# An attention and FFN layer on one core: the prologue rebuilt and the first pair's convolution placed within the FFN

## The chip, the cores and the metric

The kernel runs on one core of a Trainium2 chip. The core has five engines that work side by side: TensorE (PE in the rows, its weight loads PEld), VectorE (DVE), ScalarE (ACT), GpSimd (POOL) and SyncE (SP), which only issues DMAs here. Each has its own instruction queue, worked off in order; engines wait for each other by semaphores. PE writes to PSUM, eight banks of 128 x 512 floats; everything else lies in SBUF. The metric is the device time of one execution in microseconds (us).

## The reference, cut to what matters

```python
xn  = layernorm(x)                               # x: 1024 tokens x 256
a   = rms_norm(xn, rms_w)                        # input of the attention part
q, k, v = split(a @ w_qkv, 3)                    # 32 heads of 64
kb, vb  = (k + k_pos), (v + v_pos)               # in blocks of 64 tokens
ck  = einsum('bhnti,hoit->bhno', kb, kc_w) + kc_b    # 16 compressed keys per head
cv  = einsum('bhnti,hoit->bhno', vb, vc_w) + vc_b    # and values
comp  = softmax(q @ [mem_k, ck].T + mask) @ [mem_v, cv]
local = attention in windows of 128 tokens, each sees its own and the one before
cw  = sigmoid(a @ w_comb + b_comb)               # 3 gates per head and token
out = ((cw0 + cw1) * local + cw2 * comp) @ w_out
h   = gelu(xn @ ternary(w1).T + b1)              # ternary: round(w / mean|w|), clipped to -1, 0, 1
y   = x + out + h @ ternary(w2).T + b2
```

## The kernel before

The 32 heads are worked off as 16 pairs (`NP`), pair p after pair p - 1. Ahead of them stands a prologue with the norms, pair 0's projections and the gates, then the FFN for all tokens, and then the sixteen pairs. In each pair PE projects the next pair's k, v and q and runs its convolution (`conv`, the einsum over blocks), so only pair 0's are in the prologue. Each engine's order is the order of its code; nothing is scheduled for it. The program is straight-line code.

A product that wants more exactness than one float32r product gives is made of three: x is split into a rounded part and its rest (`xr_h`, `xr_l`, with `pw_h`, `pw_l` for the weights), and high by high, high by low and low by high are added up in PSUM. `project` does that for one projection (j) and one half of the tokens: six products of 512 columns.

PE hands its results on through a ring of two PSUM banks (`ring`). `ORDER` lists what passes through it; an item goes to bank 0 or 1 by its place. PE waits until the bank's last item was taken (`emptied`), and the taker waits until the bank is full (`filled`). In the prologue bank 0 is emptied by ScalarE and bank 1 by VectorE.

The prologue in its order, with the lines of the profile:

- VectorE takes statistics of x (`acc`) in eight blocks of 128 tokens (L865), then makes two scales for all eight at once in small steps (L868 to L880), in which ScalarE takes two roots (L711), and writes the normalised x, `xr` (L882).
- PE turns `xr` in four items through the ring, `xr0` to `xr3` (L436). ScalarE (L715, L716) and VectorE (L908, L909) each read a bank twice: as `xr_T` in float32 and as `xr_h`. The rests `xr_l` are made from the two in SBUF, the first half of the tokens by VectorE (L914), the second by GpSimd (L350).
- PE projects k, v, q of pair 0 (L444). VectorE takes the second halves `k1`, `v1`, `q1`; with k1 and v1 it also adds position terms into `kvb`, the convolution's input (L902). GpSimd does that for the first halves (L366). VectorE writes the plain layer norm into `xc` (L917), in the place of `xr`.
- ScalarE sums the absolute values of w1 and w2 (L724), VectorE adds two parts each (L931, `wsum`), and PE spreads the sums over all partitions ahead of q0 (L483); the factor from it makes the weights ternary in two passes over each (L944, L945), and ScalarE casts them (L747).
- PE makes the gates' logits from `xr_T` and `wcomb` in float32 (L491): items `g0`, `g1`.
- PE runs pair 0's convolution in four runs of 32 products (L462), with the turned layer norm, items `xn0` to `xn3` (L436), and the turned v (`v_back`, L453) between them. The turned xn is split like x (L739, L953).
- The FFN: for each half of the tokens (g) eight items `h` (L514), gelu by ScalarE (L757) and a split (L760, L972, L975), then two items `f` (L527), added to `acc` by VectorE (L982).
- GpSimd begins with constants, splits pair 0's weights (L310, L314), then builds masks (L321 to L344), makes its `xr_l`, builds its halves of `kvb`, adds b2 to `acc` (L377) and splits pair 1's weights when q1 is full.
- Behind the FFN PE makes pair 0's first scores (`sims(0, 0, 0)`, L547), VectorE reads them (`scores`, L1000), and ScalarE takes exponentials (L774). In later pairs these first scores are made at the end of the pair before.

Of the kernel before, what the change touches and what calls it, by code (L numbers as in the profile page):

```python
# [18 lines left out]
F32R = mybir.dt.float32r  # L19
# [23 lines left out]
PRO_ITEMS = ([f"xr{j}" for j in range(4)] + ["k0", "k1", "v0", "v1", "q0", "q1", "g0", "g1"]  # L43
             + [f"xn{j}" for j in range(4)] + ["t0", "t1"])
# [10 lines left out]
def layer(nc, inp, rms_w, proj_d, pos_d, conv_d, bias_d, w_comb, b_comb, w_out, w1_d, b1, w2_d, b2, out):  # L55
    with ExitStack() as ctx:
# [46 lines left out]
        ncol = sb("ncol", [P, T, 2])  # L103
        lsum = sb("lsum", [P, T, 2])
# [13 lines left out]
        keeps_w2_T_clear = sb("keeps_w2_T_clear", [P, 96])  # L118
# [16 lines left out]
        wcomb = sb("wcomb", [P, KT, 3 * H])  # L135
        stat = sb("stat", [P, 8, T])
# [11 lines left out]
        mv = sb("mv", [P, T, 2])  # L148


        bank = [ctx.enter_context(nc.psum_tensor(f"bank{n}", [P, 512], F32)) for n in range(8)]
        ring, p_conv, p_sim, p_pt, p_o = bank[0:2], bank[2], bank[3:5], [bank[5], bank[7]], bank[6]
        ck_ps = p_conv[:, 128:160]
# [7 lines left out]
        rms_in, small_in, w12_in, pos_in = sem("rms_in"), sem("small_in"), sem("w12_in"), sem("pos_in")  # L161
        proj_in = [sem(f"proj_in{s}") for s in range(2)]
# [10 lines left out]
        wscale, b2_added = sem("wscale"), sem("b2_added")  # L173
# [11 lines left out]
        xr_T_ready, x_split = sem("xr_T_ready"), [sem(f"x_split{n}") for n in range(2)]  # L185
# [38 lines left out]
        def _(sp):  # L224
# [14 lines left out]
            for g in range(4):  # L239
                sp.dma_start(acc[:, 2 * g:2 * g + 2], inp[0, 256 * g:256 * g + 256].rearrange("(b p) c -> p b c", p=P)).then_inc(x_in[g], 16)  # L240
            sp.dma_start(rms_c[:], rms_w.rearrange("(k p) -> p k", p=P), allow_slow_non_contiguous=True).then_inc(rms_in, 16)
            load_proj(0, 0)
            sp.dma_start(pos_T[:], pos_d).then_inc(pos_in, 16)
            sp.dma_start(w1_s, w1_d).then_inc(w12_in, 16)
            sp.dma_start(w2_s, w2_d).then_inc(w12_in, 16)
            sp.dma_start(b1_c[:], b1.rearrange("(f p) -> p f", p=P), allow_slow_non_contiguous=True).then_inc(small_in, 16)
            sp.dma_start(b2_r[:], b2.partition_broadcast(P)).then_inc(small_in, 16)
            sp.dma_start(bc_r[:], b_comb.partition_broadcast(P)).then_inc(small_in, 16)
            sp.dma_start(wcomb[:], w_comb.rearrange("(k p) n -> p k n", p=P)).then_inc(small_in, 16)
            load_conv(0, 0)  # L250
            sp.wait_ge(consts, 1)
# [30 lines left out]
        def _(pool):  # L282
# [37 lines left out]
            split_weights(0, 0, 0)  # L320
            link(pool.memset(mask_l[:], 0.0))  # L321
# [24 lines left out]
            pool.wait_ge(xr_T_ready, 4)  # L346
            for b in range(2):
                pool.wait_ge(emptied[b], pro(f"xr{2 + b}") // 2 + 1)
            for kt in range(KT):
                pool.tensor_tensor(out=xr_l[:, kt, 512:1024], in0=xr_T[:, kt, 512:1024], in1=xr_h[:, kt, 512:1024],  # L350
                                   op=ALU.subtract).then_inc(x_split[1], 1)

            pool.sem_inc(exp_done, FREE_EXP)
            pool.sem_inc(pt_done, FREE_PT)
            pool.sem_inc(pv_done, FREE_PV)
            for bank_free in (pt_evac, o_evac):
                pool.sem_inc(bank_free, FREE_BANK)

            def build(q, slot, kv):

                for h in range(2):
                    r = slice(64 * h, 64 * h + 64)
                    src = (k_T[slot] if kv == 0 else v_T)[r, 0:512].rearrange("p (n t) -> p t n", t=CBS)
                    pos = pos_T[r, bass.ds(q, 1), kv].rearrange("p a t -> p (a t)").unsqueeze(2).broadcast_to([64, CBS, NB // 2])
                    c = 32 * kv + 16 * h
                    pool.tensor_tensor(out=kvb[r, :, c:c + NB // 2], in0=src, in1=pos, op=ALU.add).then_inc(bd_ready, 1)  # L366
                    pool.wait_ge(bd_ready, q * 4 + (2 * kv + h + 1))

            pool.wait_ge(emptied[0], pro("v0") // 2 + 1)
            pool.wait_ge(pos_in, 16)  # L370
            build(0, 0, 0)
            build(0, 0, 1)
            pool.wait_ge(small_in, 64)
            pool.wait_ge(xn_ready, T)
            b2b = b2_r[:].unsqueeze(1).broadcast_to([P, 2, DIM])
            for m in range(4):
                pool.tensor_tensor(out=acc[:, 2 * m:2 * m + 2], in0=acc[:, 2 * m:2 * m + 2], in1=b2b, op=ALU.add).then_inc(b2_added, 1)  # L377
            pool.wait_ge(b2_added, 4)
            pool.wait_ge(filled[1], pro("q1") // 2 + 1)
            split_weights(1, 0, 1)  # L380
# [44 lines left out]
        def _(pe):  # L425
# [731 lines left out]
```

## Time and profile before

| What | us |
|---|---|
| Median of three runs (591.58, 591.74, 593.68) | 591.74 |
| The profiled execution | 593.54 |
| Its span, first to last instruction | 591.8 |
| PE busy in the span | 538.2 (91%) |
| VectorE busy | 414.9 (70%) |
| ScalarE busy | 298.3 (50%) |
| GpSimd busy | 277.2 (47%) |

The profile is of one execution, and its times are from the span's start. A row of a timeline gives start, duration, engine, line, operation, the tiles written and read, shapes and count, and in brackets the engine's idle time before it with what ended that. Instructions of an engine overlap a little, so a row's duration is a bit more than its share of a dense stretch; the start of the next row tells that. "issue" is idle time for which the profile shows no releaser. PEclk is the TensorE clock that was granted, as a share of 2.4 GHz; 0.50 is 1.2 GHz. A line can be that of a helper: L436 stands for all transposes made by `tr4`, L444 for all projections.

### The profile page before, as it was taken

What the parts mean: (1) busy time and instruction counts of PE and PEld (TensorE: products, weight loads), DVE (VectorE), ACT (ScalarE), POOL (GpSimd) and SP (SyncE); (2) the same over time, 40 slices, a digit from 0 to 9 for tenths busy, and PEclk for the clock granted to TensorE, in tenths of its full rate; (3) what the DMA queues carried; (4) which work ended last, traced back from release to release, by engine and by line L of the source; (5) the groups of instructions that cost most, each with busy time, mean ns of one, the idle gap of its engine ahead of it and who ended that gap; (6) DMA issues with size and microseconds to landing.
All of it is one profiled execution on the core that took longest, in us unless ns stands there. A gap on an engine that the chain in (4) does not pass through costs nothing.

```text
span 591.8 us, 21057 instructions
## 1 busy us (share of the span) xinstructions
PE 538.2 (91%) x8838; PEld 414.7 (70%) x8838; DVE 414.9 (70%) x1310; ACT 298.3 (50%) x860; POOL 277.2 (47%) x296
## 2 busy tenths in 40 slices
PE   5687999899999999999999999999999989999965
PEld 4465886677777777777776767687777767777744
DVE  6666758386867768586868585858686775858663
ACT  1427736455454637363645554645545372636442
POOL 6581007346463627272727373554646362725131
PEclk9599999999999999999999999999999999999979
DMA  8900019370615244352607080807061432500002
GB/s 300 359 4 1 2 34 425 142 296 28 246 80 207 118 153 172 112 214 69 255 26 299 3 323 3 320 6 298 26 248 78 179 146 95 230 12 2 2 2 73
DMA packets 19679, 82.65 MB, mean 140 GB/s; under 512 B 4736, under 2 KB 8960, under 8 KB 11008
## 3 DMA queue, kind: packets, MB, share of 16 engines
q1 hardware_dynamic: 19584, 81.29, 35.2%
q8 instruction: 70, 1.15, 0.8%
q14 instruction: 25, 0.20, 0.1%
HBM read 80.24 MB, written 1.05 MB: 137 GB/s over the span
## 4 chain that ended last, share of the span: by engine, by line
PE 62%; DVE 22%; issue 9%; ACT 5%; DMA 1%; SPq 0%; DVEq 0%; ACTq 0%
PE bank L594 11%; PE bank L577 10%; PE bank L462 8%; PE bank L444 8%; PE bank L547 6%; PE bank L569 5%; DVE s_neg L1000 3%; DVE c_g L1070 3%; PE bank L633 2%; PE bank L585 2%; PE bank L453 2%; DVE turned_o L1043 2%; ACT turned_o L790 2%; PE bank L615 1%; DVE c_p L1073 1%
## 5 line engine op out<-in xcount | busy, mean ns | idle before, releaser
L392 POOL TENSOR_TENSOR prob_pad<-prob_pad,rloc 128x384 f32<-128x384 f32 (+1 forms) x128 | 101.3, 800 | 250.5 <-DVE rloc L1034 247.0
L774 ACT ACTIVATE prob_pad<-s_neg,ncol 128x192 f32<-128x192 f32 (+1 forms) x256 | 111.7, 438 | 68.1 <-DVE ncol L1000 67.9
L790 ACT COPY turned_o<-bank 128x512 f32<-128x512 f32 (+1 forms) x128 | 64.8, 557 | 69.4 <-PE bank L569 69.3
L444 PE MATMUL bank<-xr_h,pw_h 128*128 128x512 f32 x192 | 79.1, 412 | 5.9 <-issue 4.3
L1039 DVE TENSOR_TENSOR acc<-acc,bank 128x512 f32<-128x512 f32 x64 | 44.0, 688 | 52.7 <-PE bank L594 52.7
L1000 DVE CUSTOM_DVE_ANT_0 s_neg<-bank,mask_l 128x192 f32<-128x192 f32 (+1 forms) x256 | 74.1, 344 | 6.3 <-PE bank L547 5.1
L462 PE MATMUL bank<-conv_w,kvb 128*32 128x64 f32 x4096 | 72.8, 221 | 4.5 <-issue 4.2
L444 PE MATMUL bank<-xr_l,pw_h 128*128 128x512 f32 x192 | 75.8, 395 | 0.0
L444 PE MATMUL bank<-xr_h,pw_l 128*128 128x512 f32 x192 | 75.6, 394 | 0.0
L462 PEld LDWEIGHTS bank<-conv_w,kvb 128*32 128x32 f32 x4096 | 61.0, 110 | 15.2 <-issue 13.0
L594 PE MATMUL bank<-out_w,turned_o 128*128 128x256 f32 x256 | 63.8, 392 | 2.1 <-DVE turned_o L1043 0.8
L594 PEld LDWEIGHTS bank<-out_w,turned_o 128*128 128x128 f32 x256 | 46.0, 189 | 15.3 <-DVE turned_o L1043 7.6
L774 ACT ACTIVATION_READ_ACCUMULATOR prob_pad<-s_neg,ncol 128x1 f32 x256 | 48.0, 188 | 0.0
L366 POOL TENSOR_TENSOR kvb<-v_T,pos_T 64x512 f32<-64x512 f32 x32 | 44.1, 1378 | 7.2 <-ACT v_T L696 5.8
L444 PEld LDWEIGHTS bank<-xr_h,pw_h 128*128 128x128 f32 x192 | 36.7, 191 | 13.8 <-issue 4.7
L569 PEld LDWEIGHTS bank<-ident,prob_pad 64*128 64x128 f32 x960 | 34.7, 138 | 15.4 <-issue 13.8
L1043 DVE COPY turned_o<-bank 128x512 f32<-128x512 f32 x32 | 22.1, 692 | 31.1 <-PE bank L577 31.1
L569 PE MATMUL bank<-ident,prob_pad 64*128 64x64 f32 x960 | 43.6, 229 | 0.1
L444 PEld LDWEIGHTS bank<-xr_l,pw_h 128*128 128x128 f32 x192 | 36.5, 190 | 8.2
L444 PEld LDWEIGHTS bank<-xr_h,pw_l 128*128 128x128 f32 x192 | 36.8, 192 | 6.7
L310 POOL CAST pw_h<-proj_w 128x384 fp32r<-128x384 f32 x32 | 36.9, 1180 | 3.0 <-DMA proj_w<-in_proj_dram 2.8
L577 PE MATMUL bank<-turned_o,kqv 128*64 128x128 f32 x480 | 33.9, 283 | 3.6 <-ACT turned_o L790 2.6
(159 smaller groups left out, 949.8 us busy)
## 6 DMA issues: line engine op xcount, KB each, us to landing
conv_w<-in_conv_dram SPq DMA_DIRECT2D x64, 1024.0 KB, 9.2
proj_w<-in_proj_dram SPq DMA_DIRECT2D x16, 384.0 KB, 3.6
raw<-in_w_dram SPq DMA_DIRECT2D x2, 1024.0 KB, 10.6
out_w<-in_L_attn_w_out_dram SPq DMA_DIRECT2D x16, 128.0 KB, 2.0
acc<-in_L_attn_inp_dram SPq DMA_DIRECT2D x4, 256.0 KB, 3.1
pos_T<-in_pos_dram SPq DMA_DIRECT2D x1, 1024.0 KB, 7.4
out_dram<-acc SPq DMA_DIRECT2D x4, 256.0 KB, 2.2
conv_b<-in_bias_dram SPq DMA_DIRECT2D x16, 16.0 KB, 12.0
```

Source lines behind the costliest of these rows:

```text
L310: pool.tensor_copy(out=pw_h[:, kt], in_=proj_w[slot][:, kt]).then_inc(w_split, 1)
L366: pool.tensor_tensor(out=kvb[r, :, c:c + NB // 2], in0=src, in1=pos, op=ALU.add).then_inc(bd_ready, 1)
L392: pool.tensor_tensor(out=prob[:, b % 4, :, lo:KW], in0=prob[:, b % 4, :, lo:KW], in1=rloc[:, b].unsqueeze(2).broadcast_to([P, 2, KW - lo]) ...
L444: last = pe.matmul(ps[:], w[:, kt, j, :], x[:, kt, half * 512:half * 512 + 512], start=(n == 0), stop=(n == len(parts) - 1))
L462: last = pe.matmul(p_conv[g:g + 32, 0:64], kvb[:, t, 32 * kv:32 * kv + 32], conv_w[slot][:, t, 64 * kv:64 * kv + 64], start=(t < 2), stop= ...
L569: last = pe.transpose(p_pt[sub][:, n:n + 64], prob_pad[q, f:f + P], ident[q, q])
L577: last = pe.matmul(p_o[64 * h:64 * h + 64, (b % 4) * P:(b % 4 + 1) * P].rearrange("p (s n) -> p s n", s=2), v_tok[s][:, b - 1 + c, 64 * h: ...
L594: last = pe.matmul(ps[:, m * DIM:(m + 1) * DIM], o_T[:, half, c:c + P], out_w[s][:], start=True, stop=True)
L774: act.activation(prob[:, b % 4, h, lo:KW], s_neg[:, b % 2, h, lo:KW], ACT.Exp, bias=ncol[:, b, h:h + 1], scale=-1.0, accum_out=lsum[:, b, ...
L790: act.copy(turned_o[:, 0, sub, lo:], p_pt[sub][:, lo:]).then_inc(pt_evac, 1)
L1000: ins = dve.tensor_tensor_reduce(out=s_neg[:, b % 2, h, lo:KW], in0=p_sim[h][:, (b % 2) * 256 + lo:(b % 2) * 256 + KW], in1=mask_l[:, 1 if ...
L1039: dve.tensor_tensor(out=a, in0=a, in1=ring[j % 2][:], op=ALU.add).then_inc(emptied[j % 2], 1)
```

## The change

Only the work ahead of pair 1 is touched.

- The norm is made by halves of the tokens: VectorE's small steps run once for each half, with the other half's statistics and normalisations between them.
- The turned x goes to four PSUM banks of its own (`xq`: two of the scores' banks and two others) instead of through the ring; `ORDER` loses `xr0` to `xr3`. ScalarE writes all of `xr_h`; VectorE makes `xr_l` from the bank in one pass, scale and subtract. `xr_T` is gone, and with it GpSimd's share.
- The gates' logits are three float32r products each, from `xr_h`, `xr_l` and a split `wcomb` (`wc_h`, `wc_l`, made by GpSimd).
- Pair 0's convolution moves from between the turned xn into the FFN, a run behind each fourth `h` item. Pair 0's first scores move ahead of the second half's `f` items, with VectorE's reading of them; the load of the exponentials' table stands behind the last gelu and no longer in the pairs.
- On VectorE the layer norm is written in two lots of four, the second between k1 and v1; the two sums of the weight scale (`wsum`) move behind v1, and the ternary pass over w1 is cut in halves; so is its cast on ScalarE. The cast of w2 moves behind the second gelu.
- On GpSimd the masks move behind the split of pair 1's weights.
- The loads: x, rms_w and b1 are laid out on the host so that each partition's part is contiguous; of `pos_T` only pair 0's part is loaded early; w_comb comes ahead of the convolution's weights.

```diff
             def project(j, half):
...
-            for kt in range(KT):
-                for half in range(2):
-                    if kt == 0:
-                        pe.wait_ge(xr_ready, 4 * half + 4)
-                    item_pro(f"xr{2 * kt + half}", tr4([xr[:, 4 * half + j, kt * P:kt * P + P] for j in range(4)]))
+            for half in range(2):
+                pe.wait_ge(xr_ready, 4 * half + 4)
+                for kt in range(KT):
+                    tr4([xr[:, 4 * half + j, kt * P:kt * P + P] for j in range(4)])(xq[2 * half + kt]).then_inc(xt_done, 1)
...
+            pe.wait_ge(comb_split, 2)
             for g in range(2):
                 def f(ps, g=g):
                     for j in range(4):
-                        for kt in range(KT):
-                            last = pe.matmul(ps[:, j * 96:(j + 1) * 96], xr_T[:, kt, (4 * g + j) * P:(4 * g + j + 1) * P],
-                                             wcomb[:, kt], start=(kt == 0), stop=(kt == KT - 1))
+                        parts = [(x, w, kt) for kt in range(KT) for x, w in ((xr_h, wc_h), (xr_h, wc_l), (xr_l, wc_h))]
+                        for n, (x, w, kt) in enumerate(parts):
+                            last = pe.matmul(ps[:, j * 96:(j + 1) * 96], x[:, kt, (4 * g + j) * P:(4 * g + j + 1) * P], w[:, kt],
+                                             start=(n == 0), stop=(n == len(parts) - 1))
...
                     item_pro(f"h{g}_{ft}", f)
+                    if ft % 4 == 3:
...
+                        m = 2 * g + ft // 4
+                        last = conv(0, 16 * m, 16 * m + 16)
...
-            for kt in range(KT):
-                dve.tensor_tensor(out=xr_l[:, kt, 0:512], in0=xr_T[:, kt, 0:512], in1=xr_h[:, kt, 0:512],
-                                  op=ALU.subtract).then_inc(x_split[0], 1)
...
+                    dve.scalar_tensor_tensor(out=xr_l[:, kt, c], in0=xq[n_q][:], scalar=rms_c[:, kt:kt + 1], in1=xr_h[:, kt, c],
+                                             op0=ALU.mult, op1=ALU.subtract).then_inc(x_split[half], 1)
```

VectorE's queue from k1's evacuation to q1's, before. `kvb` and `k_T` belong to k1, the later `kvb` and `v_T` to v1, L931 is the sums of the weight scale, L935 and L936 the factor:

```order
L902 TENSOR_TENSOR kvb<-bank,pos_T 64x64x8 [waits ring_filled1,pos_in,consts]
L902 TENSOR_TENSOR kvb<-bank,pos_T 64x64x8
L887 COPY k_T<-bank 128x512
L931 TENSOR_TENSOR wstat<-wstat 128x1 [waits wabs]
L931 TENSOR_TENSOR wstat<-wstat 128x1
L902 TENSOR_TENSOR kvb<-bank,pos_T 64x64x8 [waits ring_filled1]
L902 TENSOR_TENSOR kvb<-bank,pos_T 64x64x8
L889 COPY v_T<-bank 128x512
```

The same stretch of VectorE's queue in the changed kernel (L953 is the layer norm, L971 the sums):

```order
L940 TENSOR_TENSOR kvb<-bank,pos_T 64x64x8 [waits ring_filled1,pos0_in,consts]
L940 TENSOR_TENSOR kvb<-bank,pos_T 64x64x8
L925 COPY k_T<-bank 128x512
L953 TENSOR_SCALAR xr_xn<-acc,mv,stat 128x256 x4
L940 TENSOR_TENSOR kvb<-bank,pos_T 64x64x8 [waits ring_filled1]
L940 TENSOR_TENSOR kvb<-bank,pos_T 64x64x8
L927 COPY v_T<-bank 128x512
L971 TENSOR_TENSOR wstat<-wstat 128x1 [waits wabs]
L971 TENSOR_TENSOR wstat<-wstat 128x1
```

Four layer norms stand between k1 and v1 now, and the sums behind v1 and no longer ahead of it; PE waits for the sums ahead of q0 in both kernels.

PE's queue from the last gates' products to the FFN's first, before:

```order
L491 MATMUL bank<-wcomb,xr_T 128x96 x7
L462 MATMUL bank<-conv_w,kvb 32x64 [waits conv_in0,xn_ready,bd2_ready,bd_ready]
L462 MATMUL bank<-conv_w,kvb 32x64 x31
L436 MATMUL bank<-ident,xr_xn 128x128 [waits ring_emptied0]
L436 MATMUL bank<-ident,xr_xn 128x128 x3
L436 MATMUL bank<-ident,xr_xn 128x128 [waits ring_emptied1]
L436 MATMUL bank<-ident,xr_xn 128x128 x3
L462 MATMUL bank<-conv_w,kvb 32x64 x32
```

And now (L439 are the transposes of xn, L456 those of v, L528 the FFN's first products):

```order
L512 MATMUL bank<-wc_h,xr_l 128x96
L439 MATMUL bank<-ident,xr_xn 128x128 [waits ring_emptied0,xn_ready]
L439 MATMUL bank<-ident,xr_xn 128x128 x3
L439 MATMUL bank<-ident,xr_xn 128x128 [waits ring_emptied1]
L439 MATMUL bank<-ident,xr_xn 128x128 x3
L439 MATMUL bank<-ident,xr_xn 128x128 [waits ring_emptied0]
L439 MATMUL bank<-ident,xr_xn 128x128 x3
L439 MATMUL bank<-ident,xr_xn 128x128 [waits ring_emptied1]
L439 MATMUL bank<-ident,xr_xn 128x128 x3
L456 MATMUL bank<-ident,v_T 128x64 [waits ring_emptied1,ring_emptied0]
L456 MATMUL bank<-ident,v_T 128x64 x15
L528 MATMUL bank<-xn_h,w_T 128x512 [waits ring_emptied0,wt_ready]
```

The convolution's runs between the transposes are gone from this stretch; they stand behind the fourth and the eighth `h` item of each half.

## Rows read from the trace of the kernel before

**Rows 1.** Stages: us, busy PE, PEld, DVE, ACT, POOL, then PEclk, DMA, GB/s.

```profile
0.00:23.50 23.50, 10.54 (x52) 9.32 (x53) 15.19 (x38) 6.62 (x12) 17.46 (x38) 0.81 0.92 324
23.50:32.60 9.10, 8.15 (x27) 6.30 (x27) 6.77 (x13) 3.37 (x6) 2.84 (x3) 0.75 0.59 235
32.60:50.60 18.00, 13.91 (x335) 11.84 (x333) 11.64 (x16) 7.21 (x10) 13.32 (x11) 1.00 0.01 4
50.60:86.50 35.90, 33.56 (x209) 27.16 (x209) 23.70 (x35) 21.56 (x31) 0.68 (x2) 1.00 0.00 1
86.50:121.10 34.60, 30.63 (x538) 23.16 (x534) 22.71 (x84) 18.67 (x58) 16.55 (x16) 1.00 0.64 256
121.10:152.20 31.10, 30.05 (x537) 23.07 (x536) 22.62 (x76) 16.39 (x53) 16.02 (x16) 1.00 0.39 155
```

**Rows 2.** The chain of waits to the first projection: start, us, what.

```profile
7.12 0.76 DVE bn L865 x2
...
11.04 4.31 DVE xr_xn L882 x8
...
16.62 0.75 DVE xr_T L908
...
23.52 5.13 PE bank L444 x12
```

**Rows 3.** Timeline of VectorE, 3 to 51 us.

```profile
3.57 2.24 DVE L865 BATCH_NORM_STATS2 bn<-acc 128x6 f32<-128x256 f32 x6 [3.57 <-DMA acc<-in_L_attn_inp_dram]
...
24.62 2.34 DVE L917 TENSOR_SCALAR xr_xn<-acc,mv,stat 128x256 f32<-128x256 f32 x7
28.77 1.41 DVE L902 TENSOR_TENSOR kvb<-bank,pos_T 64x512 f32<-64x512 f32 x2 [1.81 <-PE bank L444]
...
30.93 1.24 DVE L931 TENSOR_TENSOR wstat<-wstat 128x1 f32<-128x1 f32 x2
...
40.61 1.92 DVE L944 TENSOR_SCALAR raw<-raw,wstat 128x2048 f32<-128x2048 f32 x1
...
48.81 1.28 DVE L944 TENSOR_SCALAR raw<-raw,wstat 128x2048 f32<-128x2048 f32 x1
```

**Rows 4.** Timeline of GpSimd, 30 us on: its half of k for the convolution.

```profile
30.73 2.79 POOL L366 TENSOR_TENSOR kvb<-k_T,pos_T 64x512 f32<-64x512 f32 x2 [6.18 <-ACT v_T L696]
```

**Rows 5.** Timeline of PE, 36 to 51 us, and of ScalarE behind it.

```profile
36.32 3.71 PE L491 MATMUL bank<-wcomb,xr_T 128*128 128x96 f32 x32
39.96 1.10 PE L462 MATMUL bank<-conv_w,kvb 128*32 128x64 f32 x64
...
50.62 0.50 PE L514 MATMUL bank<-xn_h,w_T 128*128 128x512 f32 x1 [1.43 <-ACT w_T L747]
...
51.38 1.92 ACT L747 ACTIVATE w_T<-raw 128x2048 fp32r<-128x2048 f32 x1 [0.82 <-DVE raw L945]
```

**Rows 6.** PE's groups by line and shape, 14 to 97 us: busy, mean ns, idle before.

```profile
L527 PE MATMUL bank<-w_T,g_h 128*128 128x256 f32 x64 | 15.8, 287 | 1.0 <-DVE g_l L975 1.0
...
L491 PE MATMUL bank<-wcomb,xr_T 128*128 128x96 f32 x32 | 3.7, 274 | 0.0
```

**Rows 7.** Busy time in two short stretches, columns as in rows 1.

```profile
14.50:15.00 0.50, 0.00 (x0) 0.00 (x0) 0.50 (x2) 0.50 (x2) 0.36 (x2) 0.50 0.99 394
567.50:569.00 1.50, 0.02 (x1) 0.02 (x1) 1.40 (x5) 1.29 (x6) 0.00 (x0) 0.50 0.00 0
```

**Rows 8.** Timeline of PE: two rests and what came behind each.

```profile
13.39 0.66 PE L436 MATMUL bank<-ident,xr_xn 128*128 128x128 f32 x4 [4.28 <-DVE xr_xn L882]
...
568.98 1.30 PE L633 MATMUL bank<-ident,c_p 128*96 128x128 f32 x5 [3.89 <-DVE c_p L1074]
```

**Rows 9.** Timeline of PE in pair 0, 86 to 109 us.

```profile
86.50 0.29 PE L604 MATMUL bank<-sel,conv_s 128*64 128x16 f32 x4
...
98.79 1.08 PE L633 MATMUL bank<-ident,c_p 128*96 128x128 f32 x8 [0.92 <-DVE c_p L1074]
...
107.74 1.02 PE L462 MATMUL bank<-conv_w,kvb 128*32 128x64 f32 x57 [1.94 <-issue]
```

More of the change, by code:

```diff
@@ L881, in _, with bn_stats, col @@
-            for b in range(T):
-                dve.tensor_scalar(xr[:, b], acc[:, b], mv[:, b, 0:1], stat[:, 0, b:b + 1], ALU.subtract, ALU.mult).then_inc(xr_ready, 1)
+            def bn_stats(b0, b1):
+                for b in range(b0, b1):
+                    if b % 2 == 0:
+                        dve.wait_ge(x_in[b // 2], 16)
+                    last = dve.bn_stats(out=bn[:, b], in_=acc[:, b])
+                return last
+            def col(n, h):
+                return stat[:, n, 4 * h:4 * h + 4]
@@ new lines, in var_eps, with mean_square @@
+            def var_eps(h):
+                for b in range(4 * h, 4 * h + 4):
+                    last = dve.bn_aggr(out=mv[:, b], in_=bn[:, b])
+                link(last)
+                dve.tensor_scalar(col(2, h), mv[:, 4 * h:4 * h + 4, 1], LN_EPS, None, ALU.add).then_inc(rt_in, 1)
+            def mean_square(h):
+                dve.wait_ge(rt_out, 2 * h + 1)
+                link(dve.reciprocal(col(6, h), col(4, h)))
+                link(dve.tensor_tensor(out=col(0, h), in0=col(6, h), in1=col(6, h), op=ALU.mult))
+                link(dve.tensor_tensor(out=col(1, h), in0=col(0, h), in1=mv[:, 4 * h:4 * h + 4, 1], op=ALU.mult))
+                dve.tensor_scalar(col(3, h), col(1, h), RMS_EPS, None, ALU.add).then_inc(rt_in, 1)
@@ L884, in take @@
+            link(bn_stats(6, 8))
+            var_eps(1)
+            both_scales(0)
+            normed(0)
+            normed(1)
+            mean_square(1)
+            normed(2)
+            normed(3)
+            both_scales(1)
+            for b in range(4, T):
+                normed(b)
             def take(name, slot, ps):
@@ L925, in prep0 @@
                 take(name, 0, ps).then_inc(emptied[1], 1)
+            for b in range(4):
+                layer_normed(b)
+            dve.wait_ge(consts, 3)
+            dve.wait_ge(pos0_in, 16)
             prep0("k1")
+            for b in range(4, T):
+                layer_normed(b)
+            prep0("v1")
             dve.wait_ge(wabs, 4)
@@ L963, in conv_out, with scores @@
                 dve.tensor_tensor(out=conv_s[:], in0=p_conv[:, 0:64], in1=conv_b[slot][:], op=ALU.add).then_inc(conv_evac, 1)
-            conv_out(0, 0, 0)
+            def scores(p, b):
+                lo = 0 if b else 64
+                dve.wait_ge(sim_done, p * T + (b // 2 * 2 + 2))
+                dve.wait_ge(exp_done, (p * T + b) * 2 + 2)
+                dve.sem_inc(step_begun, 1)
+                for h in range(2):
+                    ins = dve.tensor_tensor_reduce(
+                        out=s_neg[:, b % 2, h, lo:KW], in0=p_sim[h][:, (b % 2) * 256 + lo:(b % 2) * 256 + KW],
+                        in1=mask_l[:, 1 if b else 0, lo:], scale=-1.0, scalar=-NEG * 2, op0=ALU.add, op1=ALU.min,
+                        accum_out=ncol[:, b, h:h + 1])
+                ins.then_inc(sim_read, 1)
             dve.wait_ge(b2_added, 4)
```

353 lines of the change are left out of this document (172 added, 181 removed).

## The prediction

> **What bounds the kernel now.** I read the stages first, then the chain of waits up to the first projection, then the engines' timelines stage by stage. The table by stage [rows 1] is read by its PE column: in pair 1 PE is busy 30.05 of 31.10 us, and the change touches nothing there but one 0.2 us instruction of ScalarE in every second pair, an engine that is busy 16.39 of the 31.10. So fifteen pairs stay, and the questions are when pair 0 starts (86.50 [rows 9]) and how long it takes. Ahead of it PE works 10.54 of 23.5 us before the first projection, 8.15 of 9.1 to q0, 13.91 of 18.0 to the FFN and 33.56 of 35.9 in the FFN [rows 1]. The chain [rows 2] shows who sets the first stretch: VectorE (DVE). Its statistics end at 7.88, the small steps of the two scales reach to 11.04, eight normalisations take 4.31, then a ring of two banks passes four turned quarters, and PE starts its first projection at 23.52, when DVE has made xr_l.
>
> The profiled execution took 593.54 us for a span of 591.8; the median of the three runs is 591.74. I take differences in the span and apply them to the median.
>
> **A, up to k0: 7.7 us gained.** From its start at 3.57, DVE's queue now holds eight statistics (six took 2.24 [rows 3], so 3.0), the small steps twice (3.16 for one set, 7.88 to 11.04 [rows 2]; about 2.6 without the waits for ScalarE, which now lie beside other work) and eight normalisations. Alone these take 0.33 each (seven in 2.34 [rows 3]); in the old place they took 4.31 [rows 2] beside GpSimd, whose mask building moves behind the q projections. 3.0 + 5.2 + 2.7 = 10.9, so 14.4. The turned quarters have four banks of their own and wait for no evacuation; ScalarE rounds each, and DVE subtracts straight from PSUM, two passes for the first half at 0.75 (the nearest row, one pass over a bank with the same scalar [rows 2]). k0 can start at 15.8 instead of 23.52. Bounds 15.1 (ScalarE's waits wholly hidden) and 17. The x and rms loads become contiguous; the last x quarter landed at 7.1 [rows 2], and DVE gets to it at about 7.5, so I cost this at nothing; were x later, DVE would wait, at most 1.
>
> **B, k0 to q0: 3.1 us lost.** Before, this took 9.1 [rows 1]. Twelve products of k took 5.13 at half clock [rows 2]; at full clock they would take 2.6 to 2.8. PE's clock stood at 0.50 from 14.5 on, after a rest and four transposes [rows 7, 8]; now the rest is shorter, so I take the middle, k1 done at 19.8. DVE turns k1 out in 2.16 (28.77 to 30.93 [rows 3]): 22.0. Here the order changes: four layer norms stand next (1.3 alone), while GpSimd builds the v half (1.4 an instruction [rows 4]); a DVE pass of their kind took 1.92 beside GpSimd and 1.28 alone [rows 3]. I add 1.2 (bounds 0 and 2.4): 24.5. Then v1 is turned out, 2.16, and only then come the two sums for the weight scale, 1.24 [rows 3]: 27.9. PE waits for those sums ahead of q0, and its v1 was done at about 23.5, so it stands still for some 4 us where it stood for none. q0 at 28.0: 12.2 instead of 9.1. Bounds 26 and 29.5. Queued behind PE's wait are q, the gates and the turned xn; ScalarE (for q0) and DVE (for q1) wait for them.
>
> By the Trainium skill (SBUF — State Buffer, Who interferes with whom) a VectorE instruction in a two-port mode, or with two SBUF inputs while GpSimd reads SBUF, waits for GpSimd's whole instruction; the 1.92 against 1.28 agrees. By that rule each of the four layer norms and both sums could wait for a build or an addition of b2, which is the third rival.
>
> **C, q0 to the FFN: 1.5 us gained.** Before, 18.0 [rows 1]. Now: q, twelve products at full clock 2.8, and 1.7 more because the clock is likely at half after a rest of some 4 us, as it stood at 0.50 after a rest of 3.89 late in the kernel [rows 7, 8]. Bounds 0 and 2.5. Then the gates: 48 float32r products of 96 columns replace 16 float32 ones that took 3.71 in 32 records [rows 5]. No row shows float32r at 96 columns. The nearest is float32r at 256: 128 of them, of which a row shows half, together 15.8 busy, so 0.123 each [rows 6], 5.9 for 48; scaled by columns 2.2. I take 3.7, about half-way. The convolution's four runs leave this stretch, but PE was not its limit: from the gates' end to the first FFN product it took 10.6 (40.03 to 50.62 [rows 5]), set by VectorE and ScalarE. The new tail: five short steps of 0.6 to 0.7, each the copy of a bank or four transposes (g1 out, turn, round, v back, t0; k1's copy, the last third of the 2.16, is 0.7), twice two subtractions from a bank at 1.41 [rows 3], the second half of w1's ternary form 1.4 (half of two passes of 1.28 [rows 3], and a little lock), and half a w1 cast, 1.0 (a whole cast is 1.92 [rows 5]): 8.3. 28.0 + 4.5 + 3.7 + 8.3 = 44.5 against 50.62: 16.5 instead of 18.0.
>
> **D, the FFN: 2.3 us lost.** The four runs of the convolution, 4.1 in all (each run 1.03 to the next instruction [rows 5]), are now inside. PE idled 2.3 of 35.9 [rows 1], waiting for gelu and for g_l, and the convolution fills that: 1.8 stays. The w2 cast (1.92, ScalarE [rows 5]) now follows the second gelu; it preceded the first, so it delays the same engine by as much. Upper bound the full 4.1. In the 8 us ahead of the FFN PE has only transposes, so its first products may run at half clock: 0 to 1.3, I take 0.5. The first scores, now ahead of the last output products, keep their PE time.
>
> By the Trainium skill (TensorE: Matmul & The Clock Gate, Part 4: PE-mode transpose) transposes do not count as PE work in the way matmuls do; the 0.50 after the transposes at 13.39 [rows 8] agrees, and by that rule the FFN would start at half clock, 1.3 rather than 0.5.
>
> **E, pair 0: 0.6 us gained.** It took 34.6 where pair 1 took 31.1 [rows 1]. Its first exponentials and their table load now lie within the FFN, so DVE's compressed softmax starts earlier; PE waited 0.92 for that [rows 9]. Bounds 0 and 0.92. The 1.94 of issue in its convolution [rows 9] falls while the next pairs' weights load, and these loads still begin at the FFN's end, so it stays, give or take 2.
>
> Sum: 7.7 - 3.1 + 1.5 - 2.3 + 0.6 = 4.4; span 587.4, median 587.3. Taken as independent, the bounds make about 2.5 either way.
>
> **Rivals.**
> The gate products cost as much as float32 (18%). For: the same 96 columns and the same stationary loads, three times as often. Against: at 256 columns a float32r product costs about one float32 record of 96. Price: 3.71 / 16 = 0.232 each, 11.1 in all, 7.4 more, of which 0.5 covers DVE's first ternary pass: 594.2, no change that can be told.
> They do not even overlap (8%). Each at the full length of a gate record, 0.274 [rows 6] (these now lie 0.116 apart): 13.2, 9.5 more: 596.8, slower. It decides from 0.24 each; below 0.17 some gain is left.
> DVE pays the lock everywhere (14%). Every DVE pass on SBUF between 22 and 40 waits for one GpSimd instruction of 1.4 [rows 4], the norms (2.4 instead of 1.2), both sums and the ternary passes: about 3 more, 590.3, no change. For: GpSimd has the builds, b2, the second weight split and the masks, all there. Against: the masks are short.
> Nothing falls (12%). Full clock at k, q and the FFN, and no lock: q0 at 26, the FFN at 41: 583.3.
>
> **How the numbers follow.** My forecast has 48%: 587.3, itself 584.8 to 589.8. The range, 583.2 to 595.0, leaves out half of the good case, the slower one and the dear end of the first rival, 2 in 10. Half a per cent, 2.96 us, is about what a measurement of this kernel can tell from no change. Faster by more: the forecast and the good case, 60%. Within: 32%. Slower: 8%.
>
> **What would show it.** k0's first product at 15 to 17; a PE wait of about 4 before q0 that DVE's sums end; 48 gate records in 2 to 6 us; the first FFN product at 43 to 46; 37 to 39 from there to pair 0's first product, near 82; pair 0 in about 34. The prediction falls if the gates take over 10 us, or if fifteen pairs change their 31.1.

## The result and the profile after

The changed kernel takes 596.56 us (median of six runs, 594.69 to 597.87; the kernel before 591.74). The ratio of the means is 1.0067, 95% interval 1.0034 to 1.01: slower by 0.7%. The forecast was 587.3, with a range of 583.2 to 595.0. The profiled execution took 597.53 for a span of 595.7.

The stages of the changed kernel, cut at the same events as in [rows 1]: up to the first projection, to q0, to the first FFN product, to pair 0, pair 0, pair 1; behind them short stretches of PE's work. Columns as there. What lies between the gates and the FFN, the turned xn and v, is called the tail below.

```profile
0.00:16.70 16.70, 10.52 (x52) 9.88 (x53) 11.41 (x41) 4.37 (x9) 8.91 (x17) 0.84 0.80 269
16.70:29.35 12.65, 7.11 (x27) 5.26 (x27) 10.95 (x18) 6.16 (x11) 8.48 (x7) 0.90 0.96 397
29.35:50.45 21.10, 17.34 (x94) 14.91 (x94) 9.11 (x14) 6.51 (x11) 13.79 (x27) 0.58 0.04 13
50.45:90.10 39.65, 39.51 (x465) 32.51 (x465) 25.18 (x43) 25.66 (x42) 0.68 (x2) 0.93 0.01 2
90.10:125.10 35.00, 32.07 (x536) 24.32 (x535) 22.09 (x76) 15.86 (x48) 15.89 (x16) 0.95 0.63 254
125.10:156.20 31.10, 30.05 (x535) 23.06 (x535) 22.63 (x76) 16.34 (x52) 16.03 (x16) 1.00 0.39 155
34.80:38.30 3.50, 3.50 (x33) 3.50 (x31) 3.06 (x5) 0.48 (x1) 3.16 (x4) 0.95 0.00 0
38.60:41.60 3.00, 3.00 (x16) 3.00 (x15) 0.00 (x0) 0.00 (x0) 2.39 (x8) 0.50 0.00 0
41.60:50.45 8.85, 5.08 (x35) 3.82 (x34) 6.05 (x9) 3.94 (x7) 6.06 (x15) 0.50 0.00 1
50.50:55.40 4.90, 4.90 (x12) 3.88 (x13) 3.47 (x5) 3.28 (x5) 0.00 (x0) 0.50 0.00 0
110.20:113.40 3.20, 3.20 (x78) 2.39 (x75) 1.20 (x8) 1.20 (x5) 1.37 (x2) 0.50 0.83 335
```

The first stage is 6.8 shorter than before, and the stages up to pair 1 give back more than that: +3.6 to q0, +3.1 to the FFN, +3.8 in the FFN, +0.4 in pair 0. The fifteen other pairs take 470.6 as before (595.7 - 125.1, against 591.8 - 121.1). The column to look at is PEclk: 0.58 in the stage from q0 to the FFN, where before it was 1.00. Four of the last five lines cut that up. The gates run at full clock for some 3.4 us, then at half, while PE is busy all the time (3.00 of 3.00); the transposes behind them and the FFN's first twelve products (4.90 of 4.90) are at half clock too. The last line lies in pair 0, where the clock is at half once more. In the kernel before, nothing between 28.1 and 567 ran below full clock.

PE's timeline around its waits, and VectorE's queue ahead of the longest of them (start, duration, what; in brackets the idle time before and what ended it):

```profile
23.93 0.39 PE L447 MATMUL bank<-xr_l,pw_h 128*128 128x512 f32 x1
28.90 0.59 PE L503 MATMUL bank<-wstat,ones 128*128 128x2 f32 x2 [4.58 <-DVE wstat L971]
29.35 0.77 PE L447 MATMUL bank<-xr_h,pw_h 128*128 128x512 f32 x1
...
38.37 0.28 PE L512 MATMUL bank<-wc_h,xr_l 128*128 128x96 f32 x1
38.48 0.35 PE L512 MATMUL bank<-wc_h,xr_h 128*128 128x96 f32 x1
38.63 0.41 PE L512 MATMUL bank<-wc_l,xr_h 128*128 128x96 f32 x1
38.85 0.41 PE L512 MATMUL bank<-wc_h,xr_l 128*128 128x96 f32 x1
...
47.73 1.11 PE L456 MATMUL bank<-ident,v_T 64*128 64x64 f32 x16 [1.56 <-DVE xn_l L986]
50.45 0.80 PE L528 MATMUL bank<-xn_h,w_T 128*128 128x512 f32 x1 [1.60 <-ACT w_T L754]
...
101.70 1.08 PE L644 MATMUL bank<-ident,c_p 128*96 128x128 f32 x8 [0.44 <-DVE c_p L1121]
110.02 1.28 PE L486 MATMUL bank<-k_T,q_T 64*64 64x192 f32 x10 [1.89 <-issue]
```

```profile
20.46 1.41 DVE L940 TENSOR_TENSOR kvb<-bank,pos_T 64x512 f32<-64x512 f32 x2 [0.91 <-PE bank L447]
21.90 0.69 DVE L925 COPY k_T<-bank 128x512 f32<-128x512 f32 x1
22.63 3.48 DVE L953 TENSOR_SCALAR xr_xn<-acc,mv,stat 128x256 f32<-128x256 f32 x4
26.03 1.40 DVE L940 TENSOR_TENSOR kvb<-bank,pos_T 64x512 f32<-64x512 f32 x2
27.46 0.69 DVE L927 COPY v_T<-bank 128x512 f32<-128x512 f32 x1
28.19 0.66 DVE L971 TENSOR_TENSOR wstat<-wstat 128x1 f32<-128x1 f32 x2
```

PE's last v product is at 23.93, and it stands until VectorE's sums (L971) are through, as the forecast had it. At 38.48 the starts of the gate products, until then 0.11 apart, become 0.21 apart: that is the clock, in the middle of an unbroken row of products.

### The profile page after: what moved, and what is told of

Same layout as the page of the kernel before. It is cut to its first block, busy times and chain, and to the rows that moved or that the text cites. A ratio compares the mean times of both kernels' runs of the same rounds, so it can differ in the third digit from the quotient of the medians.

```text
span 595.7 us, 21093 instructions
## 1 busy us (share of the span) xinstructions
PE 548.4 (92%) x8854; PEld 424.4 (71%) x8854; DVE 413.1 (69%) x1317; ACT 298.8 (50%) x857; POOL 274.2 (46%) x296
## 4 chain that ended last, share of the span: by engine, by line
PE 66%; DVE 23%; issue 6%; ACT 4%; DMA 1%; DVEq 0%; ACTq 0%
PE bank L605 11%; PE bank L588 10%; PE bank L447 9%; PE bank L465 9%; PE bank L486 7%; PE bank L580 5%; DVE s_neg L1015 3%; DVE c_g L1117 3%; PE bank L644 3%; PE bank L556 3%; PE bank L456 2%; DVE turned_o L1090 2%; ACT turned_o L803 2%; DVE pc_T L932 2%; PE bank L626 2%
## 5 line engine op out<-in xcount | busy, mean ns | idle before, releaser
L447 PEld LDWEIGHTS bank<-xr_l,pw_h 128*128 128x128 f32 x192 | 36.7, 191 | 8.4
L313 POOL CAST pw_h<-proj_w 128x384 fp32r<-128x384 f32 x32 | 35.1, 1123 | 6.1 <-PE bank L447 3.8
```

The source lines that it names most:

```text
L447: last = pe.matmul(ps[:], w[:, kt, j, :], x[:, kt, half * 512:half * 512 + 512], start=(n == 0), stop=(n == len(parts) - 1))
```

## The experiments

The theories. **Order**: VectorE's sums behind v1 make PE wait, and the rest costs clock at q as well. **Clock**: the float32r gates and the tail without the convolution leave PE with work at which its clock falls, and the FFN starts at half. **Gate price**: the products themselves are dearer than forecast. The rival to all: VectorE and ScalarE set the pace there, and PE's waits and clock cost nothing.

Each ratio is to runs of the kernel before that were made beside that kernel's; their medians were 592.67, 592.73 and 592.81.

| Kernel | us | to the kernel before, 95% interval |
|---|---|---|
| the changed kernel again | 596.77 | 1.006 (1.0038 to 1.0081) |
| sums early | 591.71 | 0.9983 (0.9963 to 1.0003) |
| PE filled in the wait for the sums | 593.23 | 1.0016 (0.9994 to 1.0038) |
| PE filled in gates and tail | 594.30 | 1.0021 (0.9998 to 1.0044) |
| gates in float32 | 592.88 | 0.9996 (0.9975 to 1.0018) |
| convolution back | 591.85 | 1.0011 (0.9989 to 1.0032) |
| sums early, convolution back | 587.73 | 0.9906 (0.9875 to 0.9936) |
| the kernel before, convolution into the FFN | 596.96 | 1.0074 (1.0049 to 1.01) |
| xn turned early | 586.21 | 0.9882 (0.9829 to 0.9935) |
| xn turned early, convolution out of the FFN | 584.45 | 0.9862 (0.9828 to 0.9896) |

**The changed kernel again**, unaltered.

> The changed kernel itself again, unaltered, beside the others. Both theories: 596.56 give or take 1.5, PE's wait ahead of q0 about 4.6. How much its clock stretches move between executions is what this run is for: if the half clock in gates, transposes and FFN start follows from the kernel's work, it is there again, within some us of 38.5 to 55.6; if it was a chance of one execution, it is gone and the span is 4 shorter.

596.77. Half clock from 38.38 to 55.45, against 38.54 to 55.60 in the first profile, and the two stages from q0 to pair 0 took 21.11 and 39.76. So the stretch comes again, but hardly in every execution. Of the twelve of this kernel, seven (596.54 to 597.87, both profiles among them) had a mean clock of 0.962 to 0.968 over the span and five (594.69 to 596.49) one of 0.977 to 0.980; from these shares and the span, an estimate, the five had some 11 to 21 us less at half clock. Where, no trace shows. By the median they were 2.2 faster, and still slower than the kernel before.

**Sums early.** VectorE:

```diff
             prep0("k1")
-            for b in range(4, T):
-                layer_normed(b)
-            prep0("v1")
             dve.wait_ge(wabs, 4)
             for j in range(2):
...
+            prep0("v1")
+            for b in range(4, T):
+                layer_normed(b)
             prep0("q1")
```

> The changed kernel with VectorE's two sums of the weight scale ahead of v1 again, and the second four layer norms behind v1. Order theory: the absolute sums end at 24.5, so the sums end at 25.2 and PE's wait ahead of q0 falls from 4.58 to about 1.0; q0 starts at 25.8 instead of 29.35, and with so short a rest the twelve q products stay at full clock, 2.8 instead of 5.3. Gain 3.6 + 2.5 = 6.1: about 590.5, if nothing behind them is late. Rival, VectorE sets the end of this stretch anyway: v1, the norms and the ternary passes are only pushed back, gain under 2, 595. Clock theory on what follows: if the clock fell at 38.54 because of the rest before it, the gates and the FFN's start keep full clock too, 3 to 5 more, 586; if the gates' own narrow products bring it down, it falls again some 4 us into the gates and stays down until the FFN has run some 5 us.

591.71: 5 us gained where 6 were expected. PE's wait in its timeline, and three stretches (gates; the start of the FFN; the whole FFN):

```profile
26.61 0.38 PE L503 MATMUL bank<-wstat,ones 128*128 128x2 f32 x2 [1.14 <-DVE wstat L968]
```

```profile
30.20:35.60 5.40, 5.40 (x51) 5.40 (x50) 3.33 (x5) 0.92 (x3) 5.40 (x4) 1.00 0.05 17
44.50:50.00 5.50, 5.50 (x13) 4.39 (x14) 4.48 (x6) 3.88 (x5) 4.95 (x8) 0.50 0.00 1
44.45:84.50 40.05, 39.95 (x465) 32.84 (x465) 25.94 (x43) 25.65 (x42) 7.92 (x15) 0.92 0.01 2
```

The wait is 1.14, q runs at full clock (q0 26.86, gates 30.15) and so do the gates here. The order theory holds, and PE's wait and clock did cost time, against the rival. But the clock fell again later, at 40.31 in the tail, and the FFN still started at half and took 40.05.

**PE filled in the wait.** 18 products into a bank that is not read, ahead of the wait for the sums:

```diff
+            for _ in range(18):
+                pe.matmul(p_sim[0][:], xr_h[:, 0, 0:P], xr_h[:, 0, 0:512], start=True, stop=True)
             pe.wait_ge(wsum, 2)
```

> The changed kernel with 18 extra float32r products of 512 columns on PE between v1 and the wait for the sums, into a bank that nothing reads then. They take 18 x 0.23 = 4.1 of the 4.58 that PE waits. Clock theory: PE rests no longer, the q products run at full clock, 2.8 instead of 5.3, so the span is 2.5 shorter: 594. If the rest was also the cause of the half clock from 38.54 on, then gates, transposes and the FFN's first products gain 1.6 + 1.6 + 2.4 more: 588.5. Rival, the half clock costs nothing because VectorE and ScalarE set the pace: no change, 596.5.

593.23. Stretches: q, the gates up to 37.7, their end.

```profile
30.40:33.20 2.80, 2.80 (x14) 2.34 (x14) 0.00 (x0) 1.11 (x2) 2.11 (x2) 1.00 0.01 4
33.30:37.70 4.40, 4.40 (x42) 4.40 (x41) 3.05 (x5) 1.35 (x3) 3.93 (x5) 1.00 0.00 0
37.80:39.40 1.60, 1.60 (x9) 1.60 (x9) 0.00 (x0) 0.00 (x0) 1.19 (x6) 0.50 0.00 0
```

With nothing changed but products that compute nothing of use, q takes 2.8 instead of 5.3, and the kernel is 3.3 shorter. The rest before q is what slows q. It is not what brings the clock down in the gates: with hardly a rest before them (0.58) it falls again, at 37.76, 4.5 us into them.

**Gates in float32**, two products where there were six; the rest `xr_l` is left out of the logits:

```diff
-                        parts = [(x, w, kt) for kt in range(KT) for x, w in ((xr_h, wc_h), (xr_h, wc_l), (xr_l, wc_h))]
...
+                        for kt in range(KT):
+                            last = pe.matmul(ps[:, j * 96:(j + 1) * 96], xr_h[:, kt, (4 * g + j) * P:(4 * g + j + 1) * P].bitcast(F32),
+                                             wcomb[:, kt], start=(kt == 0), stop=(kt == KT - 1))
```

> The changed kernel with the gates' logits as 16 float32 products of xr_h and wcomb, as many as before the change; the rest xr_l is left out of the logits, so this prices the product form alone. Gate theory: 3.7 instead of 7.0 for the gates, gain 3.3: 593.2. If the narrow float32r products also brought the clock down at 38.54, the transposes (about 1.6) and the FFN's first 12 products (2.4) gain as well: 589.2. Rival, the transposes and waits without the convolution between them bring the clock down in any case: 593 to 594, with the FFN still starting at half clock. Rival, the tail behind the gates is set by VectorE's ternary passes, which end at 38.0 and 46.4: the gain shrinks to under 1.

592.88. Stretches: the gates, most of the tail, the end of the tail with the FFN's start.

```profile
34.86:38.86 4.00, 4.00 (x35) 4.00 (x34) 3.05 (x5) 0.48 (x1) 3.48 (x4) 0.92 0.00 0
38.90:45.70 6.80, 3.08 (x32) 2.02 (x30) 5.13 (x8) 2.83 (x6) 5.49 (x15) 1.00 0.00 0
45.80:52.50 6.70, 5.69 (x13) 4.45 (x14) 5.52 (x7) 5.08 (x7) 5.17 (x8) 0.50 0.00 1
```

Once up (at 35.47) the clock now holds through the gates and 6.8 us of the tail, in which PE has transposes and waits, then falls (at 45.71). So the tail without the convolution is enough for the FFN to start at half; what float32r gates do by themselves is tried below, with three times as many.

**Convolution back** between the turned xn, where it was before:

```diff
+                conv(0, 16 * kt, 16 * kt + 16)
                 for half in range(2):
                     item_pro(f"xn{2 * kt + half}", tr4([xc[:, 4 * half + j, kt * P:kt * P + P] for j in range(4)]))
+            conv(0, 32, 48)
...
             v_back()
+            conv(0, 48, CBS).then_inc(conv_done, 1)
...
-                        last = conv(0, 16 * m, 16 * m + 16)
```

> The changed kernel with pair 0's four convolution runs back between the turned xn, where they stood before, and none in the FFN. Convolution theory: the FFN (39.65) loses 4.1 of runs and gets back up to 2.2 of waits for gelu, so it takes 36 to 37.8; the stretch ahead of it (8.85 from the last gate product) had 3.8 of PE waits that take the runs, so it grows by 0 to 2. Gain 1 to 3: 594.5. If the runs are also what kept the clock up there before, the FFN starts at full clock, 2.4 more: 592. Rival, the clock has already fallen in the gates and the runs are at half clock too (8.2 instead of 4.1): no gain or slower, 597 to 599.

591.85, the case in which the runs also keep the clock up. Stretches: gates, tail, FFN.

```profile
34.90:40.30 5.40, 5.40 (x53) 5.34 (x54) 3.05 (x5) 1.08 (x3) 4.69 (x8) 1.00 0.01 3
40.40:49.00 8.60, 7.04 (x288) 5.91 (x283) 5.92 (x9) 3.79 (x7) 6.98 (x18) 1.00 0.02 5
49.06:84.62 35.56, 33.62 (x208) 27.02 (x208) 25.37 (x43) 25.63 (x42) 0.68 (x2) 1.00 0.00 1
```

The four runs, 4.1 of work, cost the tail little, since most of it lies in PE's waits: from the end of the gates to the FFN it took 8.8 with them at full clock, 8.85 without them at half, and 8.1 without them mostly at full clock (gates in float32). The FFN is 4.1 shorter. PE's queue up to the last gate product is the changed kernel's, and here the clock held in the gates: whether it falls in 5.4 us of them is not settled by that queue alone. By the Trainium skill (TensorE: Matmul & The Clock Gate, Part 4: PE-mode transpose) transposes do not count as PE work in the way matmuls do; the two tails agree, 1.00 with the runs among the transposes and 0.50 without. The two also differ in PE's waits (busy 5.08 of 8.85 without the runs, 7.04 of 8.60 with them), so the rule isn't isolated here.

**PE filled in gates and tail**: a product of 512 columns behind each six gate products (seven) and eleven in the tail's waits. The edit in the gates; the others are of the same form.

```diff
+                        if 4 * g + j < 7:
+                            pe.matmul(p_sim[0][:], xr_h[:, 0, 0:P], xr_h[:, 0, 0:512], start=True, stop=True)
```

> The changed kernel with 18 extra float32r products of 512 columns on PE, into a bank that nothing reads then: seven between the gate products, two and four behind the turned xn of either half of the columns, five behind the turned v. Clock theory: at 0.23 each the seven cost 1.6 in the gates and the others lie in PE's waits (3.8); if they keep the clock up, the gates' last 15 products win 1.5, the transposes up to 1.6 and the FFN's first twelve products 2.4: 4 shorter, 592.5. Rival, the clock falls in any case and the extra products only cost, 1.6 to 3.2: 598 to 600. Rival, the tail is set by VectorE and ScalarE whatever the clock: only the FFN's 2.4 comes back, less 1.6: 595.8.

594.30. Stretches: gates, tail, FFN.

```profile
33.60:40.60 7.00, 7.00 (x57) 6.71 (x56) 3.06 (x5) 0.81 (x3) 5.91 (x11) 1.00 0.01 2
40.66:48.50 7.84, 5.91 (x44) 3.87 (x42) 6.12 (x9) 3.93 (x7) 5.83 (x15) 1.00 0.00 1
48.52:86.64 38.12, 37.74 (x465) 30.61 (x465) 25.09 (x43) 25.58 (x42) 0.68 (x2) 1.00 0.01 2
```

Seven more products in the gates, and these take no longer than in the changed kernel (7.0), since all run at full clock; tail and FFN are 1.0 and 1.5 shorter. The rival that only counts the added work (598 to 600) is out. This isolates the convolution's own price in the FFN: 38.12 with it, 35.56 without, both at full clock, 2.6.

**The kernel before with the convolution moved alone**, VectorE's `conv_out` behind the last split of g:

```diff
-                conv(0, 16 * kt, 16 * kt + 16)
...
                     item_pro(f"h{g}_{ft}", f)
+                    if ft % 4 == 3:
...
+                        last = conv(0, 16 * m, 16 * m + 16)
```

> The kernel before with one part of the change alone: pair 0's convolution out of the turned xn and into the FFN, a run behind each fourth h item; VectorE takes its result behind the last split of g. Clock theory: without the runs PE has only transposes for the 10.6 ahead of the FFN, the clock falls to half there, and the FFN starts at it: 35.87 + 4.1 of runs - 2.2 of waits filled + 2.4 = 40.2, slower by 4.3, near 597. Rival, the clock holds, since the gates here are float32: 37.8 in the FFN, near 594.6. Rival, the runs are hidden in the FFN's waits altogether: 592.7, no change.

596.96, slower by 4.2 (0.7%): about the loss of the whole change, by this part alone. The float32 gates and the tail's first half kept the clock, and it fell at 46.16, as with the float32 gates above. Stretches: the float32 gates, first and second half of the tail, FFN.

```profile
36.98:40.69 3.71, 3.71 (x35) 3.70 (x34) 0.69 (x1) 1.73 (x2) 3.63 (x4) 1.00 0.00 0
40.70:46.10 5.40, 1.94 (x14) 1.29 (x13) 4.95 (x5) 1.56 (x5) 5.05 (x5) 1.00 0.00 2
46.20:51.80 5.60, 1.60 (x19) 1.05 (x17) 3.75 (x5) 3.30 (x4) 0.91 (x1) 0.50 0.00 0
51.82:91.20 39.38, 39.27 (x464) 32.23 (x464) 23.86 (x35) 21.55 (x31) 0.68 (x2) 0.94 0.01 2
```

**Sums early and convolution back**, both edits from above:

> Two parts undone in the changed kernel: the sums of the weight scale ahead of v1 (norms behind it), and the convolution's runs between the turned xn. If order and convolution are two separate losses: q0 25.8 to 26.9, 17.5 from there to the FFN, 35.6 in the FFN, so 586 to 587 (the first alone gave 591.71, the second alone 591.85, from 596.56). Rival, both gave back the same half clock, and together they give no more than one and a half of them: 590. Rival, the order alone is worth its wait only and the convolution in the tail now waits for VectorE, whose norms lie there: 592.

587.73. From 18.1 to 560.8 the clock never fell; q0 at 25.70, the FFN at 43.40, 35.56 in it. Each alone gave back 4.9 and 4.7, both together 8.8: the two losses were separate.

```profile
43.40:78.96 35.56, 33.66 (x208) 27.02 (x209) 26.01 (x43) 25.59 (x42) 8.21 (x15) 1.00 0.01 1
```

**The gates three times over**, on that kernel, with the changed kernel's products and with the float32 ones (there `xr_l` is again left out of the logits):

```diff
-                        for n, (x, w, kt) in enumerate(parts):
+                        for n, (x, w, kt) in 3 * list(enumerate(parts)):
```

> The kernel with sums early and convolution back (587.73), its 48 float32r gate products made three times over, 144 in all; its gates took 5.46 at full clock. Theory that dense float32r products of 96 columns bring the clock down by themselves: it falls to 0.50 within the gates although PE is never idle there, and stays there to their end; 5.46 becomes 18 to 27, the time 601 to 609. Rival, the half clock in the changed kernel came from the rest and the half clock before it: 16.4 for the gates, all at full clock, 598.7.

> The same kernel with the gates as 16 float32 products of xr_h and wcomb, three times over, 48 in all; the rest xr_l is left out of the logits. Theory that the form matters: the clock holds, 48 x 0.23 = 11.1 for the gates, 587.73 - 5.46 + 11.1 = 593.4. Rival, that 96 columns are too few in either form: the clock falls within the gates as in the float32r case, 15 to 20 for the gates, 598 to 603.

608.76 and 593.87, one run each. The float32r gates in two stretches, then the float32 ones:

```profile
29.40:33.20 3.80, 3.80 (x36) 3.80 (x35) 3.32 (x5) 0.01 (x1) 3.79 (x3) 1.00 0.15 52
33.30:56.60 23.30, 23.30 (x112) 23.21 (x111) 0.00 (x0) 0.48 (x1) 12.35 (x27) 0.50 0.00 1
```

```profile
29.60:40.40 10.80, 10.80 (x101) 10.71 (x100) 3.32 (x5) 0.96 (x3) 10.09 (x13) 1.00 0.02 7
```

PE is busy without a gap in both. The float32r products lose the clock after 3.9 us and don't get it back while they last; the float32 ones, as wide, keep it. So it falls without idle time and not by the width alone. What in the form does it stays open: this is one execution of each, and the float32 gates also leave out the products with the rests.

**xn turned early.** On the changed kernel with the sums early, xn is turned into the four banks that held the turned x, the first half of the tokens ahead of q0, the second behind q1, and rounded there by ScalarE and VectorE:

```diff
+            turn_xn(0)
             pe.wait_ge(wsum, 2)
...
                 item_pro(f"q{half}", project(0, half))
+            turn_xn(1)
...
-                for half in range(2):
-                    item_pro(f"xn{2 * kt + half}", tr4([xc[:, 4 * half + j, kt * P:kt * P + P] for j in range(4)]))
```

> The changed kernel with the sums ahead of v1, and xn turned early into the four banks that held the turned x: the first half of the tokens ahead of q0, the second behind q1, with ScalarE's and VectorE's rounding of it there too. The convolution stays in the FFN. Theory that the tail behind the gates (8.85) is a chain of handovers and not work: it shrinks to turning v back, about 1.5; q0 at 26, gates to 35.5, the FFN from 37 on, 39.7 in it (half clock at its start still), 582 span, 584. Rival, VectorE's and ScalarE's work on xn and the ternary passes sets the FFN's start wherever PE turns xn: the FFN starts at 42 to 44, 589 to 591. Rival, GpSimd's addition of b2 now meets VectorE's ternary passes, 2 to 3 more: 586.5.

586.21. The tail was handovers: the FFN starts 3.5 after the last gate product instead of 8.85. It started later than the 37 expected, since ScalarE casts w1 only behind turning v out (a wait of 1.59), and it started at half clock. So the last kernel puts a convolution run behind each gate item and two behind `v_back`, and the first cast ahead:

```diff
                 item_pro(f"g{g}", f)
+                conv(0, 16 * g, 16 * g + 16)
...
             v_back()
+            conv(0, 32, CBS).then_inc(conv_done, 1)
```

> The early turned xn of the run before (586.21), with the convolution's runs out of the FFN: one behind each gate item, two behind the turned v; and ScalarE casts the first half of w1 ahead of turning v out. Theory: the runs lie in PE's waits there (0.74 and 1.59) and hold the clock up, so the FFN starts where it did, near 39.2, and takes 35.6 instead of 40.26; 4.3 shorter, 582. Rival, runs and waits only trade places, and the 4.1 of the runs is paid ahead of the FFN: FFN start at 42, 585. Rival, the clock falls in the gates as it did (34.51) and the runs go at half clock: 588.

584.45: 1.4% faster than the kernel before and 2% faster than the changed one. Of the kernel with xn early, from q0 to the FFN, and the FFN; then of the last, from the gates to the FFN, and the FFN:

```profile
25.38:38.80 13.42, 10.91 (x86) 9.62 (x86) 12.47 (x20) 5.18 (x8) 9.68 (x9) 0.84 0.30 116
38.80:79.06 40.26, 40.12 (x465) 32.84 (x465) 28.26 (x44) 25.83 (x42) 12.88 (x23) 0.93 0.01 2
```

```profile
31.20:41.42 10.22, 10.22 (x323) 9.77 (x322) 8.55 (x13) 5.35 (x8) 9.69 (x11) 1.00 0.01 4
41.42:77.09 35.67, 33.70 (x215) 27.08 (x208) 26.47 (x43) 24.92 (x42) 12.38 (x21) 1.00 0.01 1
```

The clock held and the FFN takes 35.67, as expected; but PE now has no gap from the gates to the FFN (10.22 of 10.22), so part of the runs is paid there (10.22 from the first gate product to the FFN, 9.33 with xn early alone), and q0 came 1.7 later in this execution; the time fell between forecast and first rival. Against the kernel with xn early alone the intervals overlap.

## Why the prediction was wrong

By its steps, span against span (forecast 587.4, measured 595.7; 8.3 to explain).

- **A, up to k0: 16.70, forecast 15.8.** Right in kind: 6.8 of 7.7 gained. x landed later (VectorE began at 4.32 instead of 3.57), the case that was named with "at most 1". VectorE's 10.4 from there (forecast 10.9) is luck in part, as two errors cancel: the eight normalisations took 4.36 (forecast 2.7), the first two of them 2.25 beside GpSimd's split of the weights and the next two 0.73, and the small steps about 3.1 (forecast 5.2).
- **B, k0 to q0: 12.65, forecast 12.2.** Right, with its mechanism: a PE wait of 4.58 that VectorE's sums end; four layer norms beside GpSimd's builds took 3.48 (1.37 alone, at 18.18; forecast 1.3 + 1.2), the two sums only 0.66 (forecast 1.24).
- **C, q0 to the FFN: 21.1, forecast 16.5.** This step failed, by 4.6. q's half clock cost 2.5 where 1.7 was taken: 0.8. The tail took 8.85 for 8.3: 0.5. The gates took 7.0 for 3.7: 3.3. Of that, 1.7 is price: at full clock 48 products took 5.4 (0.113 each). The forecast went half-way from 48 at 0.123, the price at 256 columns, towards that price scaled by columns, 2.2 in all, though the float32 gates' records, of the same 96 columns, lay 0.116 apart: the two rows agreed, and the columns did not matter. The other 1.6 is the clock falling in the gates, which no term held; both profiles have it, but hardly every execution. In this stage the forecast asked what PE's rest does to the clock, never what its work does.
- **D, the FFN: 39.65, forecast 38.2.** The convolution's net price, 2.6, was forecast as 1.8, and the half clock at the start, 1.5 (39.65 against the 38.12 at full clock), as 0.5. The reason given for it, transposes ahead of the FFN, is enough by itself with float32 gates (two runs above); in the changed kernel the clock had fallen before them, in the gates. The term was kept small although its own bounds reached to 1.3.
- **E, pair 0: 35.0, forecast 34.0.** PE's wait for the compressed softmax (c_p) fell from 0.92 to 0.44, within its bounds, and a stall of 1.89 stayed as forecast. Behind the stall the clock was at half for 3.4 us of unbroken work (110.22 to 113.63), where before it was 1.00; that costs 1.7, an estimate as half of it, and no term held it. In twelve profiles with the same code there pair 0 took 33.3 to 36.7.
- **Rivals.** The first, gate products as dear as float32, has the right place and the wrong price: 0.113, not 0.232. The second, products that do not overlap, is out. The third, GpSimd's lock on every pass, is right for B's norms and for one ternary pass over half of w1 (1.38 at 36.64, beside GpSimd's next split; its twin 0.69 at 45.70), which ends before the gates do. The two sums, 0.66 together, did not wait for a GpSimd instruction each. The fourth, nothing falls, is out. The case that came was in no rival: the clock at half for 17 us, from the gates into the FFN.

So the gain of A was made and given back: 3.6 by an order in which VectorE's sums come last, and nearly 7 in the two stages behind q0, by the half clock at q, in the gates and at the FFN's start, by dearer gates and by a convolution that had been nearly free between the transposes. That the order and the convolution are each worth about 5 us is shown by undoing them, one at a time and together.

## What to carry to other kernels

Price a narrow product by the nearest record with a stationary operand of the same width, not by its columns. Before moving PE work to where PE waits, see what is left where it stood: work that fills PE's gaps between transposes is nearly free there, and may be what keeps the clock at 2.4 GHz for the stage behind. Where a chain of handovers sets a stretch, more banks and an earlier start shorten it (here from 8.85 to 3.5).

## What the runs showed of the hardware

- A float32r product of 96 columns took 0.112 to 0.114 at full clock and 0.213 at half, one of 256 columns 0.123 [rows 6]; a float32 product of 96 columns shows as two records of 0.113 each (10.85 for 96). Weight loads fill the gates without a gap (3.50 of 3.50); at full clock they start 0.112 apart. By the Trainium skill (TensorE: Matmul & The Clock Gate, LDWEIGHTS (loading the stationary operand)) a load takes its columns over 1.2 in ns, an estimate of 0.107 us for 128. The trace is near it at full clock and not at half (0.213 apart); by the page the gates would be 5.1, an estimate, where 5.4 was measured at full clock.
- TensorE's clock fell to 0.50 in an unbroken row of such float32r products, 3.9 to 5.0 us after their start in four kernels (the changed one, the filled wait, the gates three times, xn early), and held for 10.8 us of float32 ones. In three others the gates' 5.4 us passed at full clock (sums early, convolution back, both). PE's busy share shows no difference, and what decides between the two isn't shown.
- In single pairs PE stalls with "issue", in no fixed pair, though pair 3 took 31.96 to 32.64 in seven of the twelve profiles; in the changed kernel's pair 3 (32.63 instead of 31.10) this row begins behind such a stall:

```profile
207.28 0.75 PE L465 MATMUL bank<-conv_w,kvb 128*32 128x64 f32 x36 [0.86 <-issue]
```

In all fourteen profiles each such stall of more than 0.7 between 90 and 545, 22 in number, ends 1.3 to 1.6 us after the end of a 16 KB packet of the instruction queue (for the 1.89 in pair 0: packet 107.47 to 108.56, stall to 110.02). So PE probably waits for its instructions there; no run changed anything to try it. With the same code, the fifteen pairs took 468.0 to 472.2 in all in the profiles of the changed kernel and its variants.
